# Parts stored by sequence, low weight parts on GpSimd, and key stores that run on past their stage

**Trace summary.** The page is one execution under the profiler, slowest core; times in us unless marked ns, Lnnn a source line. Parts: engine busy times, 40 slices in busy tenths (PEclk is TensorE's granted clock), DMA queues, the critical chain, the costliest instruction groups (busy, mean ns, idle before and its releaser), DMA issues. The chain is left out here.

```text
span 948.2 us, 14788 instructions
## 1 busy us (share of the span) xinstructions
PE 775.7 (82%) x5192; PEld 596.3 (63%) x5200; DVE 694.4 (73%) x1112; ACT 550.8 (58%) x867; POOL 128.3 (14%) x100
## 2 busy tenths in 40 slices
PE   4919999999459999999995663798999865984998
PEld 4707888888338877888874331566666543441998
DVE  1644999998687676767754883688888746994897
ACT  2637998885345555445543553255555544876993
POOL 2000000000022220222205950000000002330000
PEclk9958999999869999999997878599999996997899
DMA  9940000000110000000005489356665000000022
GB/s 244 230 62 1 1 1 1 0 1 1 36 64 1 1 0 0 0 0 0 0 1 147 103 163 232 63 103 117 117 121 101 5 4 3 1 0 0 26 67 86
DMA packets 49190, 49.88 MB, mean 53 GB/s; under 512 B 16537, under 2 KB 45209, under 8 KB 47481
## 3 DMA queue, kind: packets, MB, share of 16 engines
q1 hardware_dynamic: 49137, 49.18, 23.7%
HBM read 33.37 MB, written 15.40 MB: 51 GB/s over the span
## 5 line engine op out<-in xcount | busy, mean ns | idle before, releaser
L888 PE MATMUL c_ps_h<-c_xk,c_wk 128*128 128x512 f32 x384 | 97.7, 404 | 18.7 <-DVE c_xk L827 9.5
L1279 DVE TENSOR_REDUCE a_top<-a_ps_s 128x4 f32<-128x480 f32 x128 | 78.1, 650 | 28.2 <-PE a_ps_s L1361 27.3
L888 PEld LDWEIGHTS c_ps_h<-c_xk,c_wk 128*128 128x128 f32 x384 | 69.8, 191 | 44.4 <-DVE c_square L853 20.8
L896 PE MATMUL c_ps_o<-c_wv,c_squares 128*128 128x256 f32 x768 | 94.2, 284 | 0.0
L1260 ACT ACTIVATE a_probs<-a_ps_p 120x512 f32<-120x512 f32 x128 | 70.0, 589 | 40.6 <-PE a_ps_p L1375 40.4
L896 PEld LDWEIGHTS c_ps_o<-c_wv,c_squares 128*128 128x128 f32 x768 | 92.7, 192 | 0.1
L1361 PE MATMUL a_ps_s<-k_pack,q_pack 97*128 97x120 bf16 x512 | 52.7, 232 | 29.4 <-PEq L978 15.1
L1707 PE MATMUL o_ps<-w_out,o_hi 128*128 128x256 f32 x256 | 63.3, 289 | 16.0 <-DVE o_lo L1675 15.9
L780 ACT ACTIVATE c_square<-c_ps_h 128x512 f32<-128x512 f32 x64 | 38.3, 598 | 61.0 <-PE c_ps_h L888 58.2
L1361 PEld LDWEIGHTS a_ps_s<-k_pack,q_pack 97*128 97x128 bf16 x512 | 35.8, 104 | 52.4 <-issue 26.4
L1707 PE MATMUL o_ps<-w_out,o_lo 128*128 128x256 f32 x256 | 62.3, 285 | 0.0
(11 more groups left out here) (261 smaller groups left out, 1808.6 us busy)
## 6 DMA issues: line engine op xcount, KB each, us to landing
q_parts<-p_q_parts SPq DMA_DIRECT2D x48, 128.0 KB, 4.1
q_pack<-q_parts SPq DMA_DIRECT2D x16, 384.0 KB, 5.3
xs<-in_x SPq DMA_DIRECT2D x4, 1024.0 KB, 12.8
q_pack<-q_parts SPq DMA_DIRECT2D x16, 256.0 KB, 6.1
out<-xs SPq DMA_DIRECT2D x16, 256.0 KB, 2.2
k_parts<-s_k_parts SPq DMA_DIRECT2D x24, 120.0 KB, 5.6
k_pack<-k_parts SPq DMA_DIRECT2D x16, 180.0 KB, 5.7
q_pack<-q_parts SPq DMA_DIRECT2D x16, 128.0 KB, 6.3
```

Of the source, the lines that this page charges most:

```text
L888: last = pe.matmul(ps_h[h % 2][:], w_k[w_part][:, k, h * P:(h + 1) * P], k_parts[x_part][:, k, :], start=(n == 0 and k == 0), stop=(n == l ...
L896: last = pe.matmul(banks[j // 2][:, (j % 2) * C:(j % 2 + 1) * C], acts[:, k, j * P:(j + 1) * P], weight[:, k, :], start=(n == 0 and k == 0 ...
L1279: dve.tensor_reduce(top[:, tile, quad * 4:quad * 4 + 4], ps_s[n % 2][:, 0:4 * S2].rearrange("p (h s) -> p h s", h=4), AX.X, ALU.max, negat ...
```

**Starting point.**

| what | before |
|---|---|
| time, median of 3 runs | 951.41 us (950.39 to 951.51) |
| time of the profiled execution | 950.01 us |
| span of the profiled execution | 948.2 us |
| busy share of the span: PE, DVE, ACT, POOL | 82%, 73%, 58%, 14% |
| first matmul group of time mix waited for | 20.8 us, ACT t_yhat (L475) |
| a value store (480 KB), issue to landing, median | 5.4 us |
| a store of key parts (120 KB, 24 in all), issue to landing, median | 5.6 us |
| a store of query parts (128 KB, 48 in all), issue to landing, median | 4.1 us |
| the store queue's last query-part issues (14 of them) | 578.29 us, for 11.83 us |
| attention's first scores matmul (L1361) waited for | 15.1 us, the start of its block |

**Computes.**

```python
x = x + _L0_attn_ref(_layernorm(x), ...)                       # RWKV: time mix, then channel mix
x = x + _L0_xattn_ref(ctx_1024, _layernorm(x), mask, Wq, Wk, Wv, Wo)
x = x + _L0_ffn_ref(_layernorm(x), W_in, b_in, W_out, b_out)

# time mix: the products whose weights the first stage prepares
xk = xn * tmk + xx * (1 - tmk)        # xx is xn one token earlier; the same for xv, xrr
k = xk @ Wk.T
# attention: the keys and values come from the context alone, the queries from x
q = (tgt @ Wq.T);  k = (src @ Wk.T);  v = (src @ Wv.T)
scores = einsum('bhtd,bhsd->bhts', q, k) / sqrt(HD)
```

**Modification.** In the first pass the key parts lie by sequence, with the two channel chunks of a sequence side by side, so that one store writes both chunks (12 stores in place of 24). The tile of the key parts lives until time mix has ended, and the wait for their stores stands in time mix, on SP. The low weight parts are made on GpSimd, in two instructions each, and no longer on DVE in one; the high parts come two groups sooner on ACT. The statistics come after groups 1 to 4, in the middle of a group's step. In the projection pass the query parts lie by sequence as well, with one store for each part of a group (24 in place of 48).

```diff
-STATISTICS_AFTER = (2, 3, 5, 6)
+STATISTICS_AFTER = (1, 2, 3, 4)
+HIGH_AFTER = (2, 3, 4)
...
-        k_parts = m.sb("s_k_parts", [P, PARTS, CC, B * S2], BF16)
+        k_parts = shared["k_parts"]
...
         def keys(part, g):
-            return k_parts[:, part, :, bass.ds(g * GB * S2, GB * S2)]
+            return k_parts[:, part, g * GB:(g + 1) * GB, :, :]
...
                     for part, ready in enumerate(("k1", "k2", "k3")):
                         sp.wait_ge(s[ready], done)
-                        for c in range(CC):
-                            sp.dma_start(dram["k_parts"][part, seqs, c * P:(c + 1) * P, :].rearrange("b p s -> p b s"),
-                                         k_parts[:, part, c, some].rearrange("p (b s) -> p b s", s=S2)).then_inc(s["stored"], 16)
+                        sp.dma_start(dram["k_parts"][part, seqs].rearrange("b (c p) s -> p (b c) s", p=P),
+                                     k_parts[:, part, seqs].rearrange("p b c s -> p (b c) s")).then_inc(shared["k_stored"], 16)
                 sp.wait_ge(s["w_o1_in"], 16)
-                sp.wait_ge(s["stored"], 16 * (1 + PIECES * (1 + PARTS * CC)))
+                sp.wait_ge(s["stored"], 16 * (1 + PIECES))
...
             def _(pool):
...
+                for product in range(PRODUCED):
+                    for c in range(CC):
+                        for n, (parts, factor) in enumerate(((w_now, par[:, TMK + product, c:c + 1]), (w_before, others[:, product, c:c + 1]))):
+                            pool.wait_ge(s["w_hi"], (product * CC + c) * 2 + n + 1)
+                            pool.tensor_scalar(scaled[:], w_raw[:, product, c, :], factor, None, ALU.mult).then_inc(s["rows_set"], 1)
+                            pool.wait_ge(s["rows_set"], (product * CC + c) * 2 + n + 2)
+                            pool.tensor_tensor(parts[1][:, product, c, :], scaled[:], parts[0][:, product, c, :].bitcast(F32),
+                                               ALU.subtract).then_inc(s["w_lo"], 1)
+                            pool.wait_ge(s["w_lo"], (product * CC + c) * 2 + n + 1)
...
                     step(g, g % 2)
-                    if g >= G - PRODUCED - 1 and g < G - 1:
-                        high_parts(g - (G - PRODUCED - 1))
+                    if g in HIGH_AFTER:
+                        high_parts(HIGH_AFTER.index(g))
...
-                def low_parts(product):
-                    for c in range(CC):
-                        for n, (parts, factor) in enumerate(((w_now, par[:, TMK + product, c:c + 1]), (w_before, others[:, product, c:c + 1]))):
...
-                            dve.scalar_tensor_tensor(parts[1][:, product, c, :], w_raw[:, product, c, :], factor,
-                                                     parts[0][:, product, c, :].bitcast(F32), ALU.mult, ALU.subtract).then_inc(s["w_lo"], 1)
...
                 def step(g, i):
...
+                    dve.tensor_tensor(by_sequence(k_rest[i][:]), by_sequence(chunks(ps_k[i])), keys(0, g), ALU.subtract).then_inc(s["k_rest"], 1)
+                    if g in STATISTICS_AFTER:
+                        statistics(STATISTICS_AFTER.index(g))
                     wait(dve, s["k2"], g)
...
                 for g in range(G):
                     step(g, g % 2)
-                    if g in STATISTICS_AFTER:
-                        statistics(STATISTICS_AFTER.index(g))
-                    if g >= G - PRODUCED:
-                        low_parts(g - (G - PRODUCED))
                     if g == FACTORS_AFTER:
                         factors()
...
# time mix
+            @block.sync
+            def _(sp):
+                sp.wait_ge(shared["k_stored"], 16 * PIECES * PARTS)
...
# projection
-        q_parts = [m.sb(f"p_q_parts{i}", [P, PARTS, CC, GN], BF16) for i in range(2)]
+        q_parts = [m.sb(f"p_q_parts{i}", [P, PARTS, GB, CC, T], BF16) for i in range(2)]
...
                         wait(sp, s[q_done], g, CC, CC - 1)
-                        for c in range(CC):
-                            sp.dma_start(dram["q_parts"][part, g * GB:(g + 1) * GB, c * P:(c + 1) * P, :].rearrange("b p t -> p b t"),
-                                         q_parts[i][:, part, c, :].rearrange("p (b t) -> p b t", b=GB)).then_inc(s[f"out{i}"], 16)
+                        sp.dma_start(dram["q_parts"][part, g * GB:(g + 1) * GB].rearrange("b (c p) t -> p (b c) t", p=P),
+                                     q_parts[i][:, part].rearrange("p b c t -> p (b c) t")).then_inc(s[f"out{i}"], 16)
```

More of the change, by code:

```diff
@@ L76, with __init__ @@
 class Memory:
-    def __init__(self, nc, stack, whole=None):
-        self.nc, self.stack, self.whole = nc, stack, whole or stack
+    def __init__(self, nc, stack, whole=None, side="left"):
+        self.nc, self.stack, self.whole, self.side = nc, stack, whole or stack, side
     def sb(self, name, shape, dt=F32):
-        return self.stack.enter_context(self.nc.sbuf_tensor(name, list(shape), dt))
+        return self.stack.enter_context(self.nc.sbuf_tensor(name, list(shape), dt, side=self.side))
     def ps(self, name, shape=(P, 512), dt=F32):
@@ L185, in prepare_pass @@
         w_raw = m.sb("s_w_raw", [P, PRODUCED, CC, C])
+        scaled = m.sb("s_scaled", [P, C])
         others = m.sb("s_others", [P, PRODUCED, CC])
@@ L200, in chunks, with by_sequence @@
             return bank[:, 0:CC * GB * S2].rearrange("p (c s) -> p c s", c=CC)
+        def by_sequence(buf):
+            return buf.rearrange("p c (b s) -> p b c s", b=GB)
         def keys(part, g):
-            return k_parts[:, part, :, bass.ds(g * GB * S2, GB * S2)]
+            return k_parts[:, part, g * GB:(g + 1) * GB, :, :]
         msum, var, vpe, t, std, rstd, shift, var_y, vpe_y, std_y, rstd_y, shift_y = (small[:, i, :] for i in range(12))
@@ L237, in _ @@
                 for n in range(PIECES):
-                    some = slice(n * B * S2 // PIECES, (n + 1) * B * S2 // PIECES)
                     seqs = slice(n * B // PIECES, (n + 1) * B // PIECES)
@@ L288, in step @@
                     wait(act, s["k"], g)
-                    act.activation(keys(0, g), chunks(ps_k[i]), ACT.Copy).then_inc(s["k1"], 1)
+                    act.activation(keys(0, g), by_sequence(chunks(ps_k[i])), ACT.Copy).then_inc(s["k1"], 1)
                     wait(act, s["v"], g)
@@ L294, in step @@
                     wait(act, s["k_rest"], g)
-                    act.activation(keys(1, g), k_rest[i][:], ACT.Copy).then_inc(s["k2"], 1)
+                    act.activation(keys(1, g), by_sequence(k_rest[i][:]), ACT.Copy).then_inc(s["k2"], 1)
                 turned(0, 0)
@@ L313, in _ @@
                 dve.tensor_scalar(decay[:], rise[:], -1.0, None, ALU.mult).then_inc(s["decay"], 1)
-                def low_parts(product):
-                    for c in range(CC):
-                        for n, (parts, factor) in enumerate(((w_now, par[:, TMK + product, c:c + 1]), (w_before, others[:, product, c:c + 1]))):
-                            if product == 0 and c == 0 and n == 1:
-                                dve.wait_ge(s["others"], 1)
-                            dve.wait_ge(s["w_hi"], (product * CC + c) * 2 + n + 1)
-                            dve.scalar_tensor_tensor(parts[1][:, product, c, :], w_raw[:, product, c, :], factor,
-                                                     parts[0][:, product, c, :].bitcast(F32), ALU.mult, ALU.subtract).then_inc(s["w_lo"], 1)
-                def step(g, i):
-                    wait(dve, s["k1"], g)
-                    wait(dve, s["k3"], g, back=2)
[L328 to L331, removed]
                 def statistics(load):
@@ L336, in statistics, with step @@
                         dve.bn_stats(stats[:, n, :], xs[:, n, :]).then_inc(s["stats"], 1)
+                def step(g, i):
+                    wait(dve, s["k1"], g)
+                    wait(dve, s["k3"], g, back=2)
+                    dve.tensor_tensor(by_sequence(k_rest[i][:]), by_sequence(chunks(ps_k[i])), keys(0, g), ALU.subtract).then_inc(s["k_rest"], 1)
+                    if g in STATISTICS_AFTER:
+                        statistics(STATISTICS_AFTER.index(g))
+                    wait(dve, s["k2"], g)
+                    wait(dve, s["k_rest"], g)
+                    dve.tensor_tensor(keys(2, g), by_sequence(k_rest[i][:]), keys(1, g), ALU.subtract).then_inc(s["k3"], 1)
                 def factors():
@@ L976, in project_pass, with sequences @@
             out0 out1 ones const ident scaled product ints turned attention_in rows_in""".split()}
+        def sequences(buf):
+            return buf.rearrange("p (b t) -> p b t", b=GB)
         with nc.Block() as block:
@@ L996, in _ @@
                     if g == 1:
-                        sp.wait_ge(s["out0"], 16 * PARTS * CC)
+                        sp.wait_ge(s["out0"], 16 * PARTS)
                         sp.wait_ge(s["ones"], 2 * SLOTTED)
@@ L1002, in _ @@
                     if g == 3:
-                        sp.wait_ge(s["out1"], 16 * PARTS * CC)
```

(23 more changed lines are left out.)

**Forecast.** The first pass's end was taken as bound by DVE, then a landing, the projection's later half by the store queue: 951.4 - 11 - 4.5 = 936 us, 929 to 944 in 8 of 10 cases.

**Outcome.** New time over old: 0.9884, so faster.

| what | before | after |
|---|---|---|
| time, median of 4 runs | 950.9 us (949.9 to 951.51) | 939.0 us (938.23 to 939.46) |
| ratio to before, 95% interval | | 0.9884 (0.987 to 0.9897) |
| time of the profiled execution, its span | 950.01, 948.2 us | 938.23, 936.4 us |
| busy time of PE, DVE, ACT, POOL | 775.7, 694.4, 550.8, 128.3 us | 779.8, 691.3, 551.1, 149.8 us |

The kernel became 1.2% faster, 11.9 us. The next table cuts the profiled execution of every kernel of this study into its passes, in us. The cuts are the first t_yhat on ACT, the issue of the first weight load of channel mix, that of the projection pass, the first v_block on POOL (the start of attention), and the end of the span.

The account below looks back on a forecast made before the run.

Parts of the forecast that it names:

- 11 from the first pass: End of first pass: key stores' landing and DVE's low parts leave the path, so time mix starts about 11 us sooner.
- Its steps inside the first pass: First pass: norm-factor chain near 44 to 50 us, last group until about 52, value store landing near 55.
- The chain: DVE's chain of norm factors, first pass: from 51.38 to 57.32 us before, forecast to start near 44 and end near 50.
- The value store: End of first pass: stays in the pass, issued near 49.5 us, landing 5.4 us later, ending the pass near 55.
- The allowance for GpSimd: First pass: 1 us within the 11 for DVE instructions held while GpSimd makes twelve low parts, about 1.6 us each.
- the projection's term: Projection's later half: store queue is the chain; half the issues save about 1.6 us in groups 3 to 5, about 4.5.

**Why the prediction was right in its direction and off in its size.**

The prediction was 936 us, 15 less than before: 11 from the first pass and 4.5 from the projection. The kernel took 939.0, within the range.

- **The main cause of the gain** is the first pass, as forecast. It ended at 54.1 us in place of 66.3, 12.2 us sooner, and the whole kernel gained 11.9. The prediction gave this 11 us. About 1 us of the 12.2 is luck: the pass's work on the keys began that much sooner in this trace (DVE's first instruction on them at 16.9 us for 17.9), and counted from there the gain is 11.2. The gain rested on two things at once: the wait for the key stores leaves the pass, and DVE has its chain sooner and no low parts. Both are needed. With the wait alone moved the pass ended at 61.7 us and the kernel took 945.6; with the wait put back into the changed kernel the pass ended at 59.7 and the kernel took 942.7.
- **Its steps inside the first pass** came out close. The chain was to run from 44 to 50 us and ran from 42.4 to 50.8. The value store was to be issued near 49.5 and was issued at 49.3. DVE was to end near 52 and ended at 52.8. The pass was to end near 55 and ended at 54.1, with the value store's landing last, as forecast.
- **The allowance for GpSimd was too small.** I allowed 1 us for DVE instructions held beside GpSimd. The chain took 8.4 us beside GpSimd's low parts and 5.95 with those left out, 2.5 us more. It hardly showed in the sum, since the chain started 1.6 us sooner than I had put it, of which 1 us is the luck just named. GpSimd itself took 1.9 us for a low part and not 1.6, and ended at 50.5 and not 48, still ahead of DVE. With the low parts left out the first pass ended only 1.2 us sooner (1.2 to 1.6 from DVE's first instruction on the keys), as the value store then came last.
- **The step that failed is the projection's term**: "Half as many issues save about 1.6 us in each of groups 3, 4 and 5 ... about 4.5 us". The issues did become shorter, 1.77 us in place of 3.30 for a group. But they were not the chain. The DMA engines were full, at a busy share of 1.08 to 1.10 before and after, and a store that is issued sooner lands no sooner by that much: from the last issue of group 4 to ACT's release it took 5.7 us before and 7.7 after. The pass shortened by 1.8 us in the pair of traces, but over the six kernels that store all query parts it took 85.6 us on the mean with 48 stores and 85.0 with 24, which lies within the spread; and with the 48 stores put back into the changed kernel the time was 937.8 us, not longer than 939.0. With 24 stores of half the bytes the pass lost 3.1 us more. I had read ACT's wait for "DMA" as a wait for the issue and had not asked how busy the DMA engines were in that stretch; the trace of the kernel before already had the share of 1.10 there.
- The Trainium skill, DMA: Bandwidth & Descriptors, Queues, rings and completion order, says that each DMA engine consumes the descriptors of a ring in order, and that SP owns one row of rings. By that rule a store's descriptors are begun only behind those of the reads that SP issued ahead of it. The longer landing (7.7 us for 5.7) agrees; no run here shows the order of the descriptors itself.
- **What is left of the sum.** In the pair of traces 14.0 us were won in the first pass and the projection and 2.2 lost elsewhere. One microsecond of the loss is in channel mix and returns in all five kernels that have the sooner statistics and no low parts on DVE (last section); the rest is within the scatter of the passes, up to 2.3 us from attention to the end.

**What to carry to other kernels.**

Where a pass ends with the landing of a store, ask first who reads the data; if it is not the next pass, let the source live on and wait there, and see which landing then comes last. Before you merge transfers, look at the busy share of the DMA engines in that very stretch: here it was 1.08 to 1.10, and half as many stores gave some 0.6 us, within the spread, while stores of half the bytes gave 3.1. Work moved to GpSimd was not free for DVE: small instructions beside its two-input operations took up to four times as long (0.74 us for 0.18).

**What the runs showed of the hardware.**

TensorE's clock came back later in channel mix. The granted clock in stretches of one microsecond: bounds and length, busy time of PE, PEld, DVE, ACT and POOL with their instructions, then the granted clock (0.50 is 1.2 GHz, 1.00 is 2.4 GHz), DMA busy share and GB/s; first before, then after:

```profile
275.01:276.01 1.00, 1.00 (x4) 0.72 (x3) 1.00 (x1) 0.00 (x0) 0.00 (x0) 0.50 0.00 0
276.01:277.01 1.00, 1.00 (x5) 0.82 (x4) 0.56 (x1) 0.35 (x1) 0.00 (x0) 0.78 0.00 0
277.01:278.01 1.00, 0.71 (x4) 0.24 (x2) 0.69 (x1) 0.50 (x2) 0.00 (x0) 1.00 0.00 0
```

```profile
265.29:266.29 1.00, 1.00 (x4) 0.75 (x3) 0.45 (x1) 0.52 (x1) 0.00 (x0) 0.50 0.00 0
266.29:267.29 1.00, 1.00 (x4) 0.81 (x3) 0.24 (x1) 0.00 (x0) 0.00 (x0) 0.50 0.00 0
267.29:268.29 1.00, 1.00 (x4) 0.80 (x4) 0.37 (x1) 1.00 (x2) 0.00 (x0) 0.75 0.00 0
```

The pass's first large matmuls start at 273.25 us before and at 261.80 after, behind 9.5 and 9.7 us without a matmul. By an estimate from the shares 0.78 and 0.75 the clock rises to 2.4 GHz at about 276.4 and 267.8, that is 3.2 and 6.0 us later. With the wait alone moved it rises 3.2 us after the first matmul too, and in the four other kernels 5.5 to 6.0. Channel mix takes 251.45 and 251.70 us in the two kernels whose clock rises early and 252.41 to 252.52 in the five whose clock rises late, though its code is the same in all. Why the rise comes later there was not tried.

Stores that were issued faster into full DMA engines did not land sooner: from the first issue of group 4's stores to ACT's release it took 9.0 us with six issues and 9.4 with three, before and after. And the DMA engines were full at quite different rates: at a share of 1.07 to 1.09 they moved 215 and 216 GB/s with half of each store left out and 244 and 249 GB/s with all of it.
